# A vision tower on one core: images embedded inside the loop, and features held as 128 and 64 rows

**Profiler page.** How to read it: one execution, slowest core, us unless ns; L and a number is a source line. 1 busy time by engine, 2 the same in 40 slices (tenths; PEclk the granted TensorE clock), 3 DMA queues, 4 the chain that set the end, 5 groups by cost and what they waited for, 6 DMA issues and landing times.

```text
span 8444.3 us, 128971 instructions
## 1 busy us (share of the span) xinstructions
PE 7410.8 (88%) x44631; PEld 4512.5 (53%) x44631; DVE 5668.8 (67%) x10828; ACT 3950.7 (47%) x5076; POOL 1129.1 (13%) x951
## 2 busy tenths in 40 slices
PE   6995788899888888888998888888889989888887
PEld 6994455555555555455555555555445555555554
DVE  1004577767777777777777777777777777777777
ACT  0001255555454555555555444555555554544554
POOL 2222111101111111111110111111111010111111
PEclk9886699989998898889989998898899998998998
DMA  3331111111111111111111111111111111111111
GB/s 85 90 91 30 30 37 28 36 34 37 31 30 37 29 32 37 37 37 28 34 37 37 28 33 37 27 34 37 37 31 34 34 37 35 30 33 37 27 34 36
DMA packets 259665, 316.89 MB, mean 38 GB/s; under 512 B 32657, under 2 KB 246906, under 8 KB 258852
## 3 DMA queue, kind: packets, MB, share of 16 engines
q1 hardware_dynamic: 258852, 306.76, 15.2%
HBM read 193.24 MB, written 131.91 MB: 39 GB/s over the span
## 4 chain that ended last, share of the span: by engine, by line
PE 55%; DVE 19%; issue 8%; ACT 8%; POOL 1%; DVEq 0%; DMA 0%; ACTq 0%; SPq 0%; PEld 0%; POOLq 0%; PEldq 0%
PE PS L1739 17%; PE PS L1982 12%; PE PS L1748 8%; PE PS L1927 7%; ACT big L1236 4%; DVE smax L1667 3%; DVE decays L1327 3%; PE PS L1762 2%; PE PS L1836 2%; PE PS L1985 2%; DVE decays L1326 1%; DVE gated L1335 1%; DVE gated L1334 1%; PE PS L1866 1%; PE PS L1906 1%
## 5 line engine op out<-in xcount | busy, mean ns | idle before, releaser
L1667 DVE TENSOR_REDUCE smax<-PS 128x1 f32<-128x732 f32 (+1 forms) x2338 | 2110.4, 913 | 1082.9 <-PE PS L1985 876.4
L1236 ACT ACTIVATE big<-PS 128x732 f32<-128x732 f32 (+1 forms) x2304 | 1784.9, 778 | 2248.4 <-PE PS L1985 1464.3
L1982 PE MATMUL PS<-big 96*128 96x366 bf16 (+3 forms) x9284 | 2324.0, 349 | 533.0 <-DVE smax L1667 318.5
L1982 PEld LDWEIGHTS PS<-big 96*128 96x128 bf16 (+3 forms) x9284 | 869.3, 110 | 1818.3 <-DVE smax L1667 529.9
L1985 PE MATMUL PS<-negbig,identb 128*128 128x128 bf16 (+4 forms) x5416 | 1201.3, 223 | 0.0
L1927 PE MATMUL PS<-big,V 128*17 128x366 f32 (+1 forms) x9248 | 1056.5, 536 | 97.2 <-issue 72.2
L1985 PEld LDWEIGHTS PS<-negbig,identb 128*128 128x128 bf16 (+1 forms) x5416 | 590.8, 109 | 199.6 <-issue 64.6
L972 POOL TENSOR_SCALAR V<-Vn 128x384 f32<-128x384 f32 x98 | 95.2, 972 | 3904.6 <-ACT Vn L1139 3494.7
L1739 PE MATMUL PS<-xTE,w_in 96*128 96x366 f32 x1632 | 558.0, 489 | 24.2 <-DVE x L1361 11.2
L1739 PEld LDWEIGHTS PS<-xTE,w_in 96*128 96x128 f32 x1632 | 314.5, 198 | 229.0 <-issue 22.0
L1739 PE MATMUL PS<-xTY,w 96*128 96x366 f32 x1056 | 404.9, 507 | 8.5 <-ACT hotT L1154 8.5
(11 more groups left out here) (264 smaller groups left out, 10854.3 us busy)
## 6 DMA issues: line engine op xcount, KB each, us to landing
big<-scr_qk SPq DMA_DIRECT2D x1188, 91.5 KB, 3.3
scr_qk<-decays SPq DMA_DIRECT2D x132, 411.8 KB, 3.4
big<-in_x SPq DMA_DIRECT2D x34, 588.0 KB
scr_h<-hY SPq DMA_DIRECT2D x33, 576.0 KB, 2.8
hX<-scr_h SPq DMA_DIRECT2D x32, 576.0 KB, 3.7
scr_emb<-scr_tok SPq DMA_DIRECT2D x32, 546.8 KB
inner<-scr_emb SPq DMA_DIRECT2D x34, 480.0 KB
out<-hX SPq DMA_DIRECT2D x33, 480.0 KB
```

Source lines behind the costliest of these rows:

```text
L1236: a.activation(halves(PT[0:w, GH * (n % 2) + hh, :]), pv.wide(job, w), ACT.Exp).then_inc(pv.free(job), 1)
L1667: v.tensor_reduce(smax[0:w, hd, j:j + 1], pv.wide(job, w), AX.XY, ALU.max).then_inc(pv.free(job), 1)
L1982: ins = t.matmul(pv.slot(job)[0:w, c, 0:CW], lhsT=left[0:n_rows, 128 * j:128 * j + w], rhs=right[0:n_rows, c0:c0 + CW], start=True, stop=l ...
```

**Starting point.**

| what | before |
|---|---|
| median of three runs | 8431.28 us |
| profiled execution, its own time / its span | 8446.32 us / 8444.3 us |
| TensorE busy | 7410.8 us, 88% of the span |
| VectorE / ScalarE / GpSimd busy | 67% / 47% / 13% |
| chain that ended last | 55% TensorE, 19% VectorE, 8% ScalarE, 8% issue |
| 180 to 640 us (the embedding block) | TensorE busy 428.3 of 460 us, granted clock 0.85 |
| its transposes, 200 to 620 us | 1,210, busy 52.6 + 46.6 us |
| its additions on VectorE / copies on ScalarE | 557 ns / 0.82 us each |
| 4000 to 4240 us (the loop) | TensorE busy 212.6 of 240 us, VectorE 172.7, ScalarE 120.6, GpSimd 30.3, granted clock 0.89 |
| the first body's first load | issued at 1011.0 us |
| weighting in that stretch (four column tiles) | 248 records of 536 ns, busy 28.5 us |

**Computes.**

```python
def tokens(x, w, b, cls, pos):          # x (32, 3, 224, 224), w (192, 768)
    patches = conv_general_dilated_patches(x, (16, 16), (8, 8), "VALID")   # 27 x 27 = 729 patches
    tok = einsum("bnp,dp->bnd", patches, w) + b
    return concat([cls, tok], 1) + pos  # 192 features; with a second class token 731 rows per image

def mamba_block(x):                     # 384 inner features, 16 states
    xz = rmsnorm(x) @ w_in              # 192 x 768, halves x_in and z
    u = silu(causal_conv4(x_in) + conv_b)
    dt, B, C = split(u @ w_xproj); delta = softplus(dt @ w_dt + b_dt)
    y = selective_scan(u, delta, -exp(A_log), B, C) + u * D_param
    return x + y * silu(z) @ w_out

h = tokens(...)
h = h + mamba_block(layernorm(h))
h = h + route_to_one_of_8(layernorm(h)) # 192 -> 64 -> 192, the expert by the largest logit
h = h + attention(layernorm(h))         # 12 heads of 16, the diagonal masked, softmax over 731 rows
h = h + tree_of_21_nodes(layernorm(h))  # depth 11: logits, GELU along a path, times weights_out
```

**Modification.** The embedding block keeps three images. Body i embeds image (i + 3) mod 32: SyncE loads its pixels into the memory of the transposed features (`cells_of`), GpSimd sorts them (`sort_cells`), TensorE makes blocks and tokens (`front_tensor`), ScalarE copies the blocks (`front_scalar`), VectorE adds the positions in `hX` (`front_vector`), and SyncE takes the tokens to DRAM (`tokens_out`). On SyncE's queue the shift of the next image's first heads stands ahead of the tokens and of the next `hX`. The 192 features are held as 128 rows and, in both halves of a second column block, the other 64 rows. All beats are set anew (two of the tables are shown, and those of the new pieces). In the diff a line of "..." marks what is left out.

```diff
-Z_TENSOR = [(0, "pv", []), (1, "oT2", ["oT2"]), (3, "aoT", ["aoT0", "aoT1"]), (5, "att0", ["att0"]),
-            (5, "att1", ["att1"]), (27, "x4T", ["x4T0", "x4T1"]), (37, "tree", ["tree"]), (43, "coefT", ["coefT"]),
-            (44, "out0", ["out0"]), (44, "out1", ["out1"])]
...
-Y1_TENSOR = [(13, "xnT", ["xnT0", "xnT1"]), (15, "xz0", ["xz0"]), (19, "xz1", ["xz1"]), (31, "xz2", ["xz2"]),
-             (39, "proj", ["proj"]), (43, "dt0", ["dt0"]), (45, "dt1", ["dt1"]), (47, "dt2", ["dt2"]),
-             (48, "Cc", ["Cc"]), (48, "Bc", ["Bc"]), (56, "B15", ["B15"]), (61, "C15", ["C15"]),
-             (69, "tail", ["tail"]), (69, "mix0", ["mix0"]), (69, "mix1", ["mix1"])]
...
+Z_TENSOR = [(0, "pv", []), (4, "oT2", ["oT2"]), (7, "aoT", ["aoT0", "aoT1"]), (15, "att0", ["att0"]),
+            (15, "att1", ["att1"]), (27, "x4T", ["x4T0", "x4T1"]), (29, "tree", ["tree"]), (33, "coefT", ["coefT"]),
+            (37, "out0", ["out0"]), (37, "out1", ["out1"])]
...
+Y1_TENSOR = [(21, "xnT", ["xnT0", "xnT1"]), (25, "xz0", ["xz0"]), (32, "xz1", ["xz1"]), (39, "xz2", ["xz2"]),
+             (52, "proj", ["proj"]), (55, "dt0", ["dt0"]), (56, "dt1", ["dt1"]), (57, "dt2", ["dt2"]),
+             (58, "Cc", ["Cc"]), (58, "Bc", ["Bc"]), (64, "B15", ["B15"]), (66, "C15", ["C15"]),
+             (72, "tail", ["tail"]), (72, "mix0", ["mix0"]), (72, "mix1", ["mix1"])]
...
+FRONT_TENSOR = [(66, "fb1", ["fb1"]), (66, "fb2", ["fb2"]), (69, "ft0", ["ft0"]), (69, "ft1", ["ft1"]),
+                (72, "ft2", ["ft2"])]
+FRONT_SCALAR = [(66, "fb1"), (66, "fb2")]
+FRONT_VECTOR = [(69, "ft0"), (69, "ft1"), (72, "ft2")]
...
-        xTX = sb("xTX", [KD + 1, 2, TW])
+        xTXY = sb("xTXY", [128, 4 * TW])
+        xTX = xTXY[0:KD + 1, 0:2 * TW].rearrange("p (m t) -> p m t", m=2)
+        xTY = xTXY[:, 2 * TW:4 * TW].rearrange("p (m t) -> p m t", m=2)
+        w_tok = sb("w_tok", [128, FT, D])
+        w_tok1, w_tok2 = w_tok[:, 0:4, :], w_tok[:, 4:6, :]
+        px_raw = [xTXY[:, 8 * XQ * c:8 * XQ * c + 8 * w].rearrange("p (r w) -> p r w", w=w) for c, w in enumerate((XQ, XQ, XQ + 8))]
+        px_cell1 = xTXY[:, 4 * TW - 1408:4 * TW - 512].rearrange("p (x n) -> p x n", n=128)
+        px_cell2 = xTXY[:, 4 * TW - 512:4 * TW].rearrange("p (x n) -> p x n", n=64)
+        bl1 = xTXY[:, TW:TW + FLAT + 2]
+        bl2 = xTXY[:, TW + FLAT + 2:TW + 2 * FLAT + 2]
...
-        xTY = sb("xTY", [KD, 2, TW])
-        xTE = sb("xTE", [KD, 2, TW])
+        xTE = sb("xTE", [128, 2, TW])
...
+                def load_split(dst, src):
+                    load(dst[:, 0], src[0:128])
+                    load(dst[0:64, 1], src[128:D])
+                    load(dst[64:128, 1], src[128:D])
...
-                with sp.Fori(0, B // 2) as k:
-                    for p in range(2):
-                        sp.wait_ge(px_sorted, 2 * k + (p + 1))
-                        sp.sem_inc(waits_apart, 1)
-                        load((2 * k + (p + 2)) % B, p)
-                        sp.wait_ge(tok_moved[p], 16 * k + 16)
-                        sp.sem_inc(waits_apart, 1)
-                        sp.wait_ge(patch_taken, 6 * k + (3 * p + 6))
-                        store(p)
-                    for p in range(2):
-                        sp.wait_ge(tok_stored[p], 16 * k + 32)
-                        sp.sem_inc(waits_apart, 1)
-                        move(2 * k + p, p)
...
+                for n in range(NEAR):
+                    p, k = n % 2, n // 2
+                    if n + 2 < NEAR:
+                        sp.wait_ge(px_sorted, n + 1)
+                        load(n + 2)
+                    sp.wait_ge(patch_taken, 3 * n + 6)
+                    sp.dma_start(scr_tok[p].rearrange("(t p) d -> p t d", p=FP), toks[p][0:FP, :, :]).then_inc(tok_stored[p], 16)
+                    sp.wait_ge(tok_stored[p], 16 * k + 16)
+                    sp.dma_start(scr_emb[n, 2:T, :].rearrange("(y x) d -> x y d", x=OUT),
+                                 scr_tok[p].rearrange("(x y) d -> x y d", y=NY)[:, 0:OUT, :]).then_inc(first_moved[p], 16)
+                    sp.wait_ge(first_moved[p], 16 * k + 16)
...
+            def cells_of(n):
+
+                for xq in range(4):
+                    r0 = 64 * (xq // 2) + NY * (xq % 2)
+                    for c in range(C):
+                        w = XQ + (8 if c == 2 and xq < 3 else 0)
+                        sp.dma_start(px_raw[c][r0:r0 + NY, :, 0:w],
+                                     ap["x"][n, c].rearrange("(y r) w -> y r w", r=8)[:, :, XQ * xq:XQ * xq + w]) \
+                            .then_inc(cells_in, 16)
+
+            def tokens_out(i, image):
+
+                sp.wait_ge(free[BODY.slot["ft2"]], BODY.freed(i, "ft2"))
+                sp.sem_inc(waits_apart, 1)
+                sp.dma_start(scr_tok[2].rearrange("(t p) d -> p t d", p=FP), hX[0:FP, :, :]).then_inc(tok_out, 16)
+                sp.wait_ge(tok_out, at(i, "tok_out", 16))
+                sp.sem_inc(waits_apart, 1)
+                sp.dma_start(scr_emb[image, 2:T, :].rearrange("(y x) d -> x y d", x=OUT),
+                             scr_tok[2].rearrange("(x y) d -> x y d", y=NY)[:, 0:OUT, :]).then_inc(tok_moved, 16)
...
+                sp.wait_ge(tok_moved, at(i, "tok_moved", 16))
...
-                shift_in_place(i + 1, 0, BODY, i)
+                cells_of((i + NEAR) % B)
                 sp.wait_ge(out_stored, at(i, "out_stored", 32))
                 sp.sem_inc(waits_apart, 1)
+                sp.dma_start(hX[0:FP, :, :], scr_base.rearrange("(t p) d -> p t d", p=FP)).then_inc(base_in, 16)
+                shift_in_place(i + 1, 0, BODY, i)
+                tokens_out(i, (i + NEAR) % B)
                 sp.dma_start(hX[:, :, :], scr_h[i]).then_inc(hx_in, 16)
                 stacks_in(i + 1, 2, i)
             store_out(B, ENDING, 0, B - 1)
...
+            def sort_cells(i, pv):
+
+                for job in ("v1", "k1"):
+                    g.wait_ge(pv.free(job), pv.freed(job))
+                    g.sem_inc(waits_apart, 1)
+                g.wait_ge(cells_in, at(i, "cells_in", 192))
+                g.sem_inc(waits_apart, 1)
+                for c, (px, k) in enumerate(((px_cell1, 0), (px_cell1, 1), (px_cell2, 0))):
+                    x = 8 if c == 2 else 7
+                    ins = g.tensor_scalar(px[0:120, :, 64 * k:64 * k + 64].rearrange("p x (r s) -> p r x s", s=8),
+                                          px_raw[c][0:120].rearrange("p r (x s) -> p r x s", x=x), 1.0, 0.0, ALU.mult, ALU.add)
+                ins.then_inc(cells_sorted, 1)
+                g.wait_ge(cells_sorted, at(i, "cells_sorted", 1))
+                g.sem_inc(waits_apart, 1)
+                g.memset(xTX[KD:KD + 1, 0, :], 1.0).then_inc(row_of_ones, 1)
+                g.wait_ge(row_of_ones, at(i, "row_of_ones", AHEAD + 1))
+                g.sem_inc(waits_apart, 1)
...
+            def front_scalar(i, pv):
+
+                yield "fb1"
+                a.wait_ge(pv.full("fb1"), pv.filled("fb1"))
+                a.activation(bl1[:, 0:FLAT].rearrange("p (b n) -> p b n", b=2), pv.slot("fb1")[:, :, 0:FLAT // 2],
+                             ACT.Copy).then_inc(pv.free("fb1"), 1)
+                yield "fb2"
+                a.wait_ge(pv.full("fb2"), pv.filled("fb2"))
+                a.activation(bl2[:, 0:FLAT].rearrange("p (b n) -> p b n", b=2), pv.slot("fb2")[:, :, 0:FLAT // 2],
+                             ACT.Copy).then_inc(pv.free("fb2"), 1)
...
+            def front_vector(i, pv):
+
+                for q in range(3):
+                    job = f"ft{q}"
+                    yield job
+                    if q == 0:
+                        v.wait_ge(base_in, at(i, "base_in", 16))
+                        v.sem_inc(waits_apart, 1)
+                    v.wait_ge(pv.full(job), pv.filled(job))
+                    tok = hX[0:FP, 2 * q:2 * q + 2, :].rearrange("p t d -> p (t d)")
+                    v.tensor_tensor(tok, pv.slot(job)[0:FP, 0, 0:2 * D], tok, ALU.add).then_inc(pv.free(job), 1)
...
+            def split_features(pv, job, n, w, cols, x, c_terms=()):
+
+                t.wait_ge(pv.free(job), pv.vacant(job))
+                t.sem_inc(waits_apart, 1)
+                for lhsT, rhs in [(w[:, 0, cols], x[:, 0, :])] + list(c_terms):
+                    for c in range(2):
+                        t.matmul(pv.slot(job)[0:n, c, 0:CW], lhsT=lhsT, rhs=rhs[:, c * CW:(c + 1) * CW],
+                                 start=rhs.shape[0] == 128, stop=False)
+                for c in range(2):
+                    rows = slice(64 * c, 64 * c + 64)
+                    ins = t.matmul(pv.slot(job)[0:n, c, 0:CW], lhsT=w[rows, 1, cols], rhs=x[rows, 1, c * CW:(c + 1) * CW],
+                                   start=False, stop=True)
+                ins.then_inc(pv.full(job), 1)
...
+            def split_tokens(pv, job, j0, nj, x, w, cols):
+
+                t.wait_ge(pv.free(job), pv.vacant(job))
+                t.sem_inc(waits_apart, 1)
+                for first in range(2):
```

(156 more changed lines are left out.)

124 lines of the change are left out of this document (65 added, 59 removed), and 16 rows, old and new, of tables (Y1_VECTOR, Y2_TENSOR).

**After the run.** Change in run time: -2.2%.

| | before | after |
|---|---|---|
| median | 8437.18 us (8427.99 to 8449.61, 4 runs) | 8252.68 us (8249.56 to 8255.6, 4 runs) |
| ratio, 95% interval | | 0.9783 (0.9768 to 0.9799) |
| span of the profiled execution | 8444.3 us | 8247.4 us |
| first load of the main block issued | 705.1 us | 137.2 us |
| body 1's first load issued | 1260.4 us | 702.2 us |

The kernel is 184.5 us faster. The first load of the main block marks the end of the first stage; bodies are numbered from 0. Between the two profiled executions the difference of 196.9 us is 558.2 us gained ahead of body 1, less 354.5 us given back in 30 bodies and 6.8 us at the end.

What follows compares the result with a forecast made beforehand. The prediction took TensorE to set the pace in the 32 bodies, after a separate embedding stage. From 8431 us it took 550 us for that stage and added 240 us for the bodies: 8121 us, range 7990 to 8270 us.

Steps and rivals of the forecast that it cites:

- The first stage: Ahead of the loop: 29 of 32 images leave, the stage ends near 150 us rather than 705, about 550 us saved.
- TensorE's work for an embedded image: In each body: products 15.6 us and longer transposes about 2.3 us, together 17.9 us of TensorE added.
- The new beats: Order of pieces in each body: counted as neutral, with net TensorE growth of 7.3 us taken as 7.5 us.
- The split into 128 and 64 rows: Feature products in each body: half-height pairs run side by side, saving 9.6 us, and about 1 us of the values.
- TensorE sets the pace: In the loop's 32 bodies: TensorE busy 212.6 of 240 us, and 55% of the chain that ended last.
- strongest way to the other side: In the bodies: halves don't overlap, end-of-body order adds waits of 2 us or more; 8520 us; slower overall 0.07.

Runs made afterwards that it cites:

- run 60: Not a follow-up run but a verb: in twenty bodies of the changed kernel two VectorE instructions each execute 60 times.

**Why the prediction was right in size and wrong in its account of the body.**

It forecast 8120 us (7990 to 8270) with faster at 0.90; the kernel took 8252.7 us against 8437.2 us before. That is inside the range, 17 us from its end, but the gain is 184.5 us where the forecast had about 310 us.

- **The first stage.** It was to end near 150 us instead of 705 us, for 550 us. It ended at 137.2 us, 568 us earlier. Right, and the source of all that was gained.
- **TensorE's work for an embedded image** was put at 17.9 us a body, and measured 15.5 us. The size is nearly right. The step that fails is that it lengthens the body: with the embedding's work on all engines cut to slivers the kernel took 8200.6 us, 52 us less, 1.6 us a body; with one of its six products left in each token tile, 8236.6 us.
- **The new beats, the order in which the pieces are issued, were counted as neutral.** This is the step that failed most. The kernel before with nothing but the new beats took 8838.4 us, with bodies of 242.5 us instead of 230.5 us. These 12.0 us are as much as the whole growth of the body (11.8 us); the embedding in the form of 96 and 96 rows then adds 1.0 us, and the split takes 1.2 us away. The growth was forecast at 7.5 us a body, from TensorE's net work. Embedding and split together were to cost 7.3 us a body and cost nothing (1.0 less 1.2 us); the order was to cost nothing and cost 12.0 us. That the sum stayed in the range is in part luck: two misses of the account of the body offset each other.
- **The split into 128 and 64 rows** was to save 9.6 us in the features and 1 us in the values. With 96 and 96 rows put back the kernel took 8312.9 us, so the split is worth 60 us in all, 1.2 us a body. The overlap is real: with both halves on the same rows the kernel took 8579.6 us, 327 us more. What the forecast left out is what the form of 128 and 64 rows costs, 7.7 us of TensorE's work a body (201.8 us with 96 and 96 rows, 209.5 us with 128 and 64 and no overlap; an estimate). Of it 2.4 us are transposes, because the 64 rows are written twice. The Trainium skill's page "TensorEngine Tiling (Array Packing)", section "Key Properties", says that different tiles can run in parallel and that a change of the tiling mode drains the engine. The trace agrees with the first (1.42 us for two halves one after the other, 0.82 us side by side); the route, which changes height at every product, took 5.2 us instead of 2.8 us a body, which fits the second, but no run took a drain by itself.
- **"TensorE sets the pace"** is an average. For most of the body it holds: with both halves of each pair on the same rows, about 9 us of added work made the body 9.4 us longer. It fails at the body's end. With the new beats alone VectorE is 95% busy for some 60 us there and TensorE 68%, and the embedding was put into these gaps: with slivers in its place TensorE idles 24.2 us of a body's last 80 us, with the embedding 18.0 us. With slivers TensorE does 12.0 us less a body, but its half clock takes 50.2 us a body instead of 37.2 us.

**The main cause of the outcome:** 29 embeddings leave a stage in which TensorE is busy nearly all the time, for 558 us at the start of body 1, and come back almost free (1.6 us a body) because the new order has room for them. But the bodies are 11.8 us longer, 354.5 us over 30 of them, and that is what the new order costs: put alone into the kernel before, it makes every body 12.0 us longer. It pays all the same: with the old beats and all the rest of the change the kernel took 8507.2 us, over the 8437.2 us of before. There the two parts don't add up as in the new order: embedding and split made the body 21.1 us longer, and VectorE waits 7.5 us a body for the next image's load and 7.5 us for the embedding's products. So what an embedded image costs depends on the order that it is put into.

The prediction's strongest way to the other side, at 8520 us, was that the halves don't overlap and that the new order adds waits at the body's end. The 8507.2 us come near that number for other reasons: there the halves do overlap, and the order is the old one.

Moving the state-space block alone to its later place, with all other pieces at their old beats, gave 9280.4 us and bodies of 256.0 us. Which of its steps does it, how much of the 12.0 us is its own within the full new order, and whether an order without them exists that still has room for the embedding, is open.

**What to carry to other kernels.**

Before pricing work by an engine's busy share, ask for the stretch that it is put in: about 12 us of TensorE's work cost 1.6 us a body where VectorE was the slower engine, and about 9 us cost 9.4 us where it was not. When a change comes with a new order, run the new order alone and the old order with the change: only the two together told what was paid for what. Splitting a contracted dimension into unequal heights so that halves run side by side is worth its overlap less what the uneven form costs, here about 8.8 against 7.7 us a body.

**What the runs showed of the hardware that was not expected.**

**TensorE's clock pays back part of added work.** From slivers to the full embedding, TensorE's busy time rose from 208.6 to 216.0 us a body while its work at full clock rose by 12.0 us, by the estimate above: with fewer gaps its granted clock stood at 0.5 for 37.2 us instead of 50.2 us. The mean granted clock of twenty bodies was 0.92 against 0.90.

**Small VectorE instructions wait for GpSimd's.** The timeline of both engines in the changed kernel, at the end of a body:

```profile
4261.56 1.77 POOL L1015 TENSOR_TENSOR gated<-gated,BC 128x732 f32<-128x732 f32 x1
4261.77 1.60 DVE L1748 CAST mb<-stot 128x24 bf16<-128x24 f32 x1
...
4263.59 1.73 POOL L1012 TENSOR_TENSOR gated<-inner 128x732 f32<-128x732 f32 x1
4263.70 1.66 DVE L1750 TENSOR_TENSOR stot<-stot,shift 128x24 f32<-128x24 f32 x1
4265.39 0.18 DVE L1751 CAST mb<-stot 128x24 bf16<-128x24 f32 x1
```

Instructions over 24 columns take 0.18 us, and 1.60 or 1.66 us when one of GpSimd has just begun: they end where it ends. In twenty bodies of the changed kernel `stot<-stot,shift` and the cast `mb<-stot` of `L1748` run 60 times each; the 20 of each that start during an instruction of GpSimd are the 20 that take over 0.6 us. The Trainium skill's page "SBUF — State Buffer", section "SBUF: two separate sides", says that VectorE and GpSimd share a pair of ports as an exclusive lock, held for the whole instruction by whichever starts first; of VectorE's instructions it concerns those in a two-port mode and those with two inputs in SBUF. The trace agrees for `stot<-stot,shift`, which has two such inputs; in which mode the cast runs no run shows. In twenty bodies `stot<-stot,shift` took 40.4 us instead of 11.0 us before. It is the order that puts it beside GpSimd's work: it took 39.1 us with the new beats alone, and 11.0 us with the old beats and the rest of the change. With the cast this is 2.8 us a body of VectorE's time.
